# A fused conditional convolution and feed-forward kernel: the first work of TensorE in another order

**Profiler page.** The page is one execution under the profiler, slowest core; times in us unless marked ns, Lnnn a source line. Parts: engine busy times, 40 slices in busy tenths (PEclk is TensorE's granted clock), DMA queues, the critical chain, the costliest instruction groups (busy, mean ns, idle before and its releaser), DMA issues.

```text
span 133.2 us, 4401 instructions
## 1 busy us (share of the span) xinstructions
PE 117.3 (88%) x1811; PEld 83.7 (63%) x1811; DVE 73.1 (55%) x176; ACT 45.8 (34%) x91; POOL 65.0 (49%) x89
## 2 busy tenths in 40 slices
PE   5969679995489799998999999999999998799970
PEld 5854239783247486667677776776677776587740
DVE  2535606703534088408866980986499198646422
ACT  0404117497231362245325306322630731331200
POOL 7931510900164328800882775188267628856420
PEclk9965555579756999999999999999999999999999
DMA  1999999999309300292488859494240431222222
GB/s 20 206 226 329 212 274 213 220 223 235 60 3 235 87 2 0 88 226 83 138 217 210 228 147 218 126 214 121 66 162 5 155 106 54 79 82 81 79 79 79
DMA packets 11778, 18.60 MB, mean 140 GB/s; under 512 B 2184, under 2 KB 3048, under 8 KB 11760
## 3 DMA queue, kind: packets, MB, share of 16 engines
q1 hardware_dynamic: 10736, 18.10, 52.9%
q10 hardware_dynamic: 864, 0.20, 0.9%
q0 software_dynamic: 160, 0.04, 0.3%
HBM read 14.12 MB, written 4.19 MB: 138 GB/s over the span
## 4 chain that ended last, share of the span: by engine, by line
PE 74%; issue 7%; DVE 7%; DMA 5%; ACT 2%; SPq 2%; DVEq 0%; ACTq 0%
PE ps L309 25%; PE ps L354 11%; PE ps L339 10%; PE ps L357 10%; PE ps L346 9%; DMA xs<-in_x_dram 5%; PE ps L331 3%; PE ps L288 3%; ACT xq L665 2%; DVE res L565 2%; PE ps L298 2%; PE ps L267 1%; SPq L199 1%; DVE delta L550 1%; DVE c_scale L534 1%
## 5 line engine op out<-in xcount | busy, mean ns | idle before, releaser
L309 PE MATMUL ps<-xs,conv_st 32*32 32x256 f32 x1280 | 33.7, 440 | 2.3 <-issue 1.8
L765 POOL TENSOR_TENSOR x<-xr,delta 128x512 f32<-128x512 f32 x16 | 18.7, 1167 | 32.6 <-DVE delta L550 32.6
L309 PEld LDWEIGHTS ps<-xs,conv_st 32*32 32x32 f32 x1280 | 20.4, 110 | 11.5 <-issue 5.5
L520 DVE TENSOR_REDUCE row_max<-ysb 128x2 f32<-128x512 f32 x16 | 10.9, 682 | 23.3 <-ACT ysb L659 23.3
L757 POOL TENSOR_SCALAR rounded<-ysb,c_inv 128x256 f32<-128x256 f32 x32 | 14.7, 478 | 17.4 <-DVE c_inv L536 17.4
L771 POOL TENSOR_TENSOR z_lo<-z,z_hi 128x512 fp32r<-128x512 f32 x16 | 20.4, 1277 | 4.5 <-ACT z_hi L671 3.4
L671 ACT ACTIVATE z_hi<-z 128x512 fp32r<-128x512 f32 x16 | 10.1, 632 | 36.3 <-DVE z L558 36.3
L354 PE MATMUL ps<-sign,z_hi 128*128 128x512 f32 x64 | 18.8, 415 | 1.8 <-DVE res L565 1.7
L346 PEld LDWEIGHTS ps<-mix,x 128*128 128x128 f32 x128 | 17.7, 201 | 2.5 <-issue 0.3
L339 PE MATMUL ps<-wq,xq 128*128 128x512 f16 x64 | 17.4, 397 | 1.9 <-ACT xq L665 1.9
L346 PE MATMUL ps<-mix,x 128*128 128x128 f32 x128 | 17.7, 284 | 0.0
(11 more groups left out here) (98 smaller groups left out, 90.8 us busy)
## 6 DMA issues: line engine op xcount, KB each, us to landing
xs<-in_x_dram SPq DMA_DIRECT2D x32, 256.0 KB, 5.8
xr<-in_x_dram SPq DMA_DIRECT2D x16, 256.0 KB, 4.2
out_dram<-res SPq DMA_DIRECT2D x16, 256.0 KB, 2.0
q_raw<-in_L_ffn_weight_dram SPq DMA_DIRECT2D x4, 256.0 KB, 6.7
sign_raw<-in_L_ffn_kernel_dram SPq DMA_DIRECT2D x1, 256.0 KB, 12.2
w_sb<-in_L_cond_W_dram ACTq DMA_DIRECT2D x2, 64.0 KB, 5.2
cond_raw<-in_cond_dram ACTq DMA_DIRECT2D x1, 32.0 KB, 2.2
b_col<-in_L_cond_b_dram ACTq DMA_DIRECT2D x2, 0.5 KB, 6.0
```

Of the source, the lines that this page charges most:

```text
L309: mm = pe.matmul(Y[r][C * j:C * (j + 1), HL * qs[0]:HL * (qs[-1] + 1)], conv_st[C * r:C * (r + 1), m].rearrange("k o p -> k (o p)"), xs[C ...
L765: nc.gpsimd.tensor_tensor(x1[:, t % NX1, :], xr[:, t % 4, :], delta[:, t % 2, :], ALU.add)\
```

**Starting point.**

| what | before |
|---|---|
| time, median of 2 runs | 134.58 us (134.23 to 134.93) |
| the profiled execution's own time | 134.92 us |
| its span | 133.2 us |
| PE busy | 117.3 us, 88% of the span |
| POOL, DVE, ACT busy | 65.0, 73.1, 45.8 us |
| PE on the chain that ended last | 74% |
| granted PE clock from 10.6 to 25.6 us | 0.50 of full speed |
| granted PE clock from 30.3 to 41.5 us | 0.72 of full speed |

**Computes.**

```python
out = conv_general_dilated(x, weight, padding=4, feature_group_count=4)      # 9 taps, 32 channels
out = out + (cond @ c_weight.T)[:, :, None] + bias[None, :, None]
x = x + dequantise(round(out / a_scale) @ round(w / w_scale).T)              # layer 0
h = gelu(cond @ W0 + b0); h = gelu(h @ W1 + b1)
att = softmax(h @ W2 + b2)                                                   # 8 experts
agg_w = einsum('bk,koi->boi', att, mix_weight); agg_b = att @ bias_k
y = einsum('boi,bih->boh', agg_w, x) + agg_b[:, :, None]
x = x + scale * einsum('bsi,if->bsf', y, 2 * sign - 1)                       # layer 1
```

**Patch.** On PE, the convolution of tiles 0 and 1 begins right behind MLP layer one; the context bias, `hidden2` and `logits` stand between or behind its steps. The convolution of tiles 2 and 3, which stood behind all weights, follows at once, with the turn of the attention between its steps. The layer-0 weights and the mixing weights come behind it. The programs of the other engines are as before.

```diff
--- before.py
+++ after.py
@@ -378,6 +378,9 @@
             warm(WARM[1])
             pe.wait_ge(cond_copied, 2)
             hidden1()
+            conv_inputs(0, [0])
+            pe.wait_ge(conv_copied, 1)
+            conv_step(0, [0], 0)
             pe.wait_ge(fside_copied, 1)
             for g in range(2):
                 for j in range(NB):
@@ -389,15 +392,18 @@
                                    fside_rep[:, CH * g:CH * (g + 1)].rearrange("a o p -> a (o p)"),
                                    ones[0:1, 0:NT], start=False, stop=True, tile_position=(0, C * j))
             mm.then_inc(ctx_ready, 1)
+            conv_step(0, [0], 1)
+            conv_step(0, [0], 2)
             hidden2()
-            conv_inputs(0, [0])
-            pe.wait_ge(conv_copied, 1)
+            conv_step(0, [0], 3)
+            conv_step(0, [0], 4).then_inc(conv_done, 1)
+            logits()
+            conv_inputs(0, [1])
             for m in range(MS):
-                mm = conv_step(0, [0], m)
-                if m == 1:
-                    logits()
+                mm = conv_step(0, [1], m)
+                if m == 2:
+                    attention()
             mm.then_inc(conv_done, 1)
-            attention()
             pe.wait_ge(ident_h_ready, 2)
             ffn0_weights(0)
             ffn0_weights(1)
@@ -405,7 +411,6 @@
             mixing_weights()
             ffn0_weights(2)
             ffn0_weights(3)
-            conv(0, [1])
             ffn0_scales()
             pe.wait_ge(wsc_ready, 1)
             turn_tile(0)
```

**Forecast.** It took PE to bound the steady loop, unable to catch up: 5.9 us of later weights less 0.62 us slack, or 5.3 us, less 1.5 to 2 us given back, about +3.4 us, so 138.0 us, range 134.8 to 140.6.

**After the run.** New time over old: 1.1097, so slower.

| what | before | after |
|---|---|---|
| time, median | 135.33 us (10 runs, 133.41 to 136.56) | 150.43 us (11 runs, 147.74 to 151.50) |
| ratio after / before, 95% interval | | 1.1097 (1.1011 to 1.1182) |
| the profiled execution's own time, and its span | 134.92 us, 133.2 us | 150.35 us, 148.6 us |
| PE busy, PE on the chain that ended last | 117.3 us, 74% | 123.4 us, 66% |
| "issue" on that chain | 7% | 10% |

The medians are over all runs; the ratio is taken over the faster runs of each kernel alone (up to 1.5% above its fastest).

What follows compares the result with a forecast made beforehand.

Steps and rivals of the forecast that it cites:

- The direction: Whole kernel: slower, with chances of 0.58 slower by over 2%, 0.36 within 2%, 0.06 faster by over 2%.
- ScalarE's string shifts with the weights: ScalarE, layer-0 weights to first quantised tile: shifts with the mixing weights less 0.62 us, delaying the path about 5.3 us.
- The shift of the weights: Mixing weights on TensorE: some 5.9 us later, behind 4.63 us of convolution and 1.3 us of moved work.
- only swaps work on PE: Convolution of tiles 2 and 3, 4.63 us, moved ahead of the weights: a mere swap on TensorE that delays ScalarE.
- work moved behind the arrival of x: TensorE behind the wait for x: context bias in four groups of about 0.25 to 0.3 us, and hidden2, together 1.3 us.
- the second convolution's matmuls: Convolution of tiles 2 and 3 on TensorE, ahead of the weights: 4.63 us, as in the old order.
- work would run faster if TensorE stayed busy longer: TensorE work under the half clock: may speed up with longer busy time, part of an estimated 1.5 to 2 us back.
- The time given back: Faster half-clock work and vanished issue and bias-row waits behind the first quantised tile: an estimated 1.5 to 2 us back.
- The front: Context bias and hidden2 moved from the wait for x to behind its arrival: an estimated 1.3 us on TensorE.
- The strongest way to the other side: TensorE from x's arrival: no issue hole, early clock rise, mixing weights only some 1.3 us later, time near 134.8 us.

**Why the prediction was wrong.**

The direction was right, and so was the path by which a delay of the weights reaches the time. The delay itself was not: two waits were left out of it, and the clock was read from another stretch. 138.0 us with a range to 140.6 us was forecast, 150.43 us were measured.

**The main cause.** The convolution of tiles 2 and 3 was put ahead of the weights on TensorE. Moved alone in the kernel before, it took the time from 135.97 to 148.20 us, 12.2 of the 15.1 us; put back alone in the changed kernel, it left 141.07 us. About a third of the 12.2 us is a stall of TensorE for its own instructions: with the loads that stood in the way held back, the kernel with this move alone took 143.77 us. The move holds up the mixing weights, which ScalarE must evict ahead of the first quantised tile, and adds two idle times on TensorE that the old order didn't have.

**ScalarE's string shifts with the weights: right.** The prediction said that ScalarE, which runs layer-0 weights, mixing weights, tiles 2 and 3 and the first quantised tile in that order, would shift by as much as the mixing weights, less 0.62 us of slack. The weights came out of TensorE 41.18 - 24.70 = 16.48 us later, and the first quantised tile was ready 49.01 - 33.31 = 15.70 us later. This step held within 0.2 us.

**The shift of the weights: this is the step that failed.** The prediction said that the convolution's move "only swaps work on PE", and put the shift at the 4.63 us of convolution and 1.3 us of moved work, some 5.9 us, with no new wait of TensorE. The trace of the changed kernel gives 16.5 us, in four terms:

| term, in us | predicted | measured |
|---|---|---|
| work moved behind the arrival of x, to the end of the first convolution and `logits` | 1.3 | 21.37 - 19.58 = 1.79 |
| TensorE waits for ScalarE's evictions of tiles 0 and 1 | not seen | 23.93 - 21.37 = 2.56 |
| the second convolution's matmuls | 4.63 | 3.38 + 1.08 + 2.30 = 6.76 |
| TensorE waits for its next block of instructions | not seen | 5.38 |

- *The moved work.* The context bias took 0.95 us and `hidden2` 0.62 us, together 1.57 us and not 1.3 us; the first hole in "issue" grew by 0.40 us (1.84 to 2.24 us), and the first convolution's own matmuls took 0.22 us less.
- *The evictions.* The code says that the second convolution waits until four evictions of the first are done. In the old order the weights filled that time (4.92 us from the turned layer-0 weights to the end of the mixing weights), and so no wait showed in the trace. With the two convolutions back to back it is bare, and longer still because `logits` now comes last: ScalarE first does the softmax's exponentials, and its evictions begin at 22.26 us.
- *The clock.* The 4.63 us were read from a stretch in which the granted clock was 0.71 of full speed on average: TensorE had worked without a break since 17.42 us, and the clock rose at 28.3 us. In the new order TensorE stands still in between, and the matmuls ran as at the lower level, 1.2 GHz: 2.30 us for 64 of them, as in the first convolution before (2.38 us for 64), where 0.50 was granted. This is a term that the prediction had with the other sign: it hoped that work would run faster if TensorE stayed busy longer. That the idle time kept the clock down is not shown: with the front of the change alone, TensorE worked without a break from 22.26 to 30.61 us and the granted clock stayed at 0.50.
- *The instructions.* TensorE's stalls in "issue" stand at fixed places: 449 records (weight loads, matmuls and semaphores) into its program in both kernels, and 705 records, 256 further on, in the changed one. In each of these stalls a single packet of 16384 bytes of instructions ends 1.3 to 1.6 us before work goes on. The old order has one more, of 1.48 us, a little behind the first quantised tile: it stands at 961 records, again 256 further on, and its packet ended at 34.47 us, 1.46 us before work went on. The old order did not stall at 705, as it needed that block only at about 27 us, 9.8 us after the block before it had begun to run (17.42 us); its packet came at 24.13 us. In the new order there is the semaphore ahead of the second convolution, at which TensorE stands until 23.93 us; the packet began at 29.80 us among the loads, and the 88 matmuls that were left took only 3.38 us. With the loads of x for tiles 4 and later held back behind the second convolution, the packet began 1.0 us after the semaphore, the stall was gone and the time fell from 150.43 to 145.50 us, although the edit brought a new wait of 2.73 us.

The Trainium skill bears on this last term: "Runtime: NRT & Kernel Launch", section "Instruction fetch mechanics", says that instructions are refilled in blocks of 16 KiB (256 instructions) and that the next block is fetched while the current one runs. The 256 records between the stalls and the packets of 16384 bytes agree with that. The Trainium skill also calls the cost of crossing a block mostly hidden; here 2.24 and 5.38 us were not, so the measurement decides.

**The time given back: this did not come.** The prediction took off 1.5 to 2 us, for holes behind the first quantised tile that a later TensorE would no longer meet. From the end of that tile to the convolution of tiles 4 and 5 it was 41.56 - 33.31 = 8.25 us before and 56.99 - 49.01 = 7.98 us after: 0.27 us. The hole of 1.48 us in "issue" there did go, since TensorE came to that block 14.9 us later and its instructions had landed at 34.82 us. But the first product of layer 0 now took 1.89 us, where it had taken 1.04 us at a granted clock of 1.00, and a wait of 0.41 us for VectorE came ahead of the second. Before (start us, duration us, engine, line, and the idle time ahead):

```profile
33.36 1.04 PE L339 MATMUL ps<-wq,xq 128*128 128x512 f16 x4 [0.78 <-ACT xq L665]
...
35.93 0.48 PE L331 MATMUL ps<-ident_p,rounded 128*128 128x128 f16 x3 [1.48 <-issue]
```

After:

```profile
49.06 1.89 PE L339 MATMUL ps<-wq,xq 128*128 128x512 f16 x4 [2.50 <-ACT xq L670]
...
53.42 1.87 PE L339 MATMUL ps<-wq,xq 128*128 128x512 f16 x4 [0.41 <-DVE delta L555]
```

**The front was undervalued too.** The early first convolution with the context bias and `hidden2` in it and `logits` behind it was taken as 1.3 us of moved work. With the second convolution in its old place it costs 5.1 us (141.07 against 135.97 us). Its trace shows 1.54 us of waiting for the softmax, and a clock that stayed at 0.50 of full speed from 20 to 38 us, by which the second convolution's matmuls took 6.55 us and not 4.63 us. These two were read from the trace, not taken away one by one.

**The strongest way to the other side** was that the hole of 1.84 us would vanish because TensorE idled ahead of x, and that the clock would then rise early. The hole grew to 2.24 us, though TensorE idled 1.08 us ahead of x (0.27 us before), and TensorE then had more idle time than before, not less.

What stays open: why the request for the next block waits for TensorE to pass its semaphore, and why the clock rose where it did. That the request waits is seen in the changed kernel with the later loads held back to the end of the first convolution: the DMA engines were idle from 21 to 22 us and TensorE waiting, and the packet began only at 27.19 us, behind loads queued meanwhile. It is seen again in the two kernels with the loads held back to the end of the second convolution, where the DMA engines had next to nothing to do by then and the packet began 0.9 and 1.0 us after the semaphore. A block can be asked for early: in these two the packet of the block behind, the one from 961 records on, began 1.4 and 1.0 us after TensorE had gone on at 705 records (26.38 against 24.94 us, 29.39 against 28.35 us), nearly a whole block ahead of need. The semaphore stands at 528 records, 79 into its block; that the request hangs on a place in the block behind it would fit both, and was not tested.

**What to carry to other kernels.**

Before moving a block of matmuls on one engine, walk each other engine's program to see what it does in order behind the results that are delayed, and look in the code for waits that the old order hid: a wait that never shows in a trace is not one that is free. Two long runs of small matmuls back to back can use up TensorE's instructions faster than they come in between queued loads (here a stall of 5.38 us), so useful slow work between them, or loads issued a little later, can be worth more than back-to-back matmuls. A stretch's duration read at a rising clock must not be carried over to another place: the same convolution took 4.63 us in one and 6.76 us in the other.

**What was not expected of the hardware.**

A block of 16384 bytes of instructions had its packet begun 0.9 and 1.0 us after TensorE passed a semaphore with idle DMA engines (two runs), and 5.9 us after it with the DMA engines busy (the changed kernel); TensorE stood still for 5.38 us. Holding back the loads of tiles 4 and later to the end of the first convolution also made the kernel before faster, by 1.1% (134.32 against 135.97 us, ratio 0.9887, 0.9843 to 0.9931); why was not looked into. A DMA of 8 KB took 7.86 us from issue to landing when it was issued behind such loads, and 1.9 us in the changed kernel without them. The same 16 matmuls of the mixing weights took 3.60 us in most of these executions and 1.92 us in two, in which the granted clock had risen to 1.00 by then.
